# One core, a four-layer image network: the gate stage's maxima, block layout and inverse scale rewritten

**Profiler page.** The page is one execution under the profiler, slowest core; times in us unless marked ns, Lnnn a source line. Parts: engine busy times, 40 slices in busy tenths (PEclk is TensorE's granted clock), DMA queues, the critical chain, the costliest instruction groups (busy, mean ns, idle before and its releaser), DMA issues.

```text
span 1844.5 us, 26096 instructions
## 1 busy us (share of the span) xinstructions
PE 1665.9 (90%) x9320; PEld 1569.7 (85%) x9320; DVE 1256.7 (68%) x1792; ACT 462.8 (25%) x718; POOL 357.0 (19%) x246
## 2 busy tenths in 40 slices
PE   5968879899999997787769899999999999999994
PEld 4755757899999997787758788899999999999994
DVE  5988987777777775899967778645445455544453
ACT  2223233233343332333333333301111111110100
POOL 1232222222222212544553223010000000000000
PEclk7757677899999998888879999999999999999998
DMA  7335121000000000100000000021001011100899
GB/s 178 95 86 131 38 90 36 6 1 0 0 0 0 0 0 23 40 18 12 0 1 18 18 36 17 18 92 46 23 23 45 23 58 41 63 23 23 64 114 55
DMA packets 110793, 71.63 MB, mean 39 GB/s; under 512 B 74212, under 2 KB 102806, under 8 KB 110486
## 3 DMA queue, kind: packets, MB, share of 16 engines
q1 hardware_dynamic: 105943, 70.87, 19.1%
q10 hardware_dynamic: 4800, 0.09, 0.2%
HBM read 56.70 MB, written 16.19 MB: 40 GB/s over the span
## 4 chain that ended last, share of the span: by engine, by line
PE 73%; DVE 16%; issue 7%; ACT 2%; POOL 1%; DVEq 0%; ACTq 0%; POOLq 0%
PE bank L1447 33%; PE bank L1118 9%; PE bank L1108 9%; PE bank L1543 4%; PE bank L1271 3%; PE bank L780 3%; DVE S L1357 3%; DVE curh L357 2%; PE bank L277 2%; PE bank L764 2%; PE bank L1488 1%; PE bank L320 1%; PE bank L284 1%; PE bank L743 1%; DVE hh L1652 1%
## 5 line engine op out<-in xcount | busy, mean ns | idle before, releaser
L1447 PE MATMUL bank<-xhi,kwl 128*128 (+1 forms) x1024 | 349.5, 341 | 0.0
L1447 PE MATMUL bank<-xlo,kwh 128*128 (+1 forms) x1024 | 348.6, 340 | 0.0
L1447 PE MATMUL bank<-xhi,kwh 128*128 (+1 forms) x1024 | 348.3, 340 | 0.2 <-DVEq L1905 0.2
L1846 DVE TENSOR_TENSOR prod<-sgk,bank 128x392 f32<-128x392 f32 x128 | 72.0, 562 | 267.5 <-ACT sgk L1831 267.5
L1831 ACT ACTIVATE sgk<-bank 128x392 f32<-128x392 f32 x128 | 63.8, 498 | 531.6 <-PE bank L1805 288.9
L1447 PEld LDWEIGHTS bank<-xhi,kwh 128*128 128x128 f32 x1024 | 192.7, 188 | 0.5 <-issue 0.5
L1447 PEld LDWEIGHTS bank<-xlo,kwh 128*128 128x128 f32 x1024 | 192.5, 188 | 0.0
L1447 PEld LDWEIGHTS bank<-xhi,kwl 128*128 128x128 f32 x1024 | 192.2, 188 | 0.0
L1118 PE MATMUL bank<-HH,wq 128*128 128x392 f32 x512 | 184.4, 360 | 5.3 <-DVE HL L1183 5.3
L1108 PE MATMUL bank<-XH,wq 128*128 128x392 f32 x512 | 172.1, 344 | 3.0 <-DVE XH L963 3.0
L1118 PE MATMUL bank<-HL,wq 128*128 128x392 f32 x512 | 174.3, 340 | 0.0
(11 more groups left out here) (214 smaller groups left out, 3436.5 us busy)
## 6 DMA issues: line engine op xcount, KB each, us to landing
cwraw<-in_L_conv_conv_w SPq DMA_DIRECT2D x16, 576.0 KB, 3.9
kraw<-in_L_ffn_w_gate SPq DMA_DIRECT2D x16, 512.0 KB, 3.6
kraw<-in_L_ffn_w_up SPq DMA_DIRECT2D x16, 512.0 KB, 4.7
y_d<-XC SPq DMA_DIRECT2D x8, 784.0 KB, 3.9
fin<-y_d SPq DMA_DIRECT2D x8, 784.0 KB, 8.2
out<-fin SPq DMA_DIRECT2D x32, 196.0 KB, 14.0
X<-in_x SPq DMA_DIRECT2D x12, 392.0 KB, 6.3
raw<-in_L_ffn_up_kernel SPq DMA_DIRECT2D x8, 512.0 KB, 5.5
```

The costliest lines, as they stand in the source:

```text
L1447: mm = nc.tensor.matmul(dst, w(t), v(t), start=t == 0 and k == 0, stop=t == n - 1 and k == 2)
L1846: nc.vector.tensor_tensor(prod[:, f, :], sgk[:, f, :], banks[2 + f][:, 0:TC], ALU.mult).then_inc(k_prod, 1)
```

**Starting point.**

| | before |
|---|---|
| time, median of 3 runs | 1843.14 us (1841.04 to 1844.30) |
| the profiled execution: its time, its span | 1846.33 us, 1844.5 us |
| TensorE busy | 1665.9 us (90%) |
| VectorE busy | 1256.7 us (68%) |
| ScalarE busy | 462.8 us (25%) |
| GpSimd busy | 357.0 us (19%) |
| granted TensorE clock, mean | 0.914 |

**Task.**

```python
def _zpool(x, axis):
    return jnp.stack([jnp.mean(x, axis=axis), jnp.max(x, axis=axis)], axis=1)
...
g_hw = _gate(_zpool(x, 1), ...)       # mean and maximum over the channels
g_ch = _gate(_zpool(x, 3), ...)
g_cw = _gate(_zpool(x, 2), ...)
gate = (g_hw[:, None, :, :] + g_ch[:, :, :, None] + g_cw[:, :, None, :]) * (1.0 / 3.0)
return x * gate
...
def quantize_to_mxfp4(w, block_size=BLOCK_SIZE):      # blocks of 32 along K
    amax = jnp.max(jnp.abs(wb), axis=1, keepdims=True)
    exp = jnp.floor(jnp.log2(jnp.maximum(amax, 1e-30))) - 2.0
    scales = jnp.exp2(exp)
    x = wb / scales
    idx = jnp.digitize(jnp.abs(x), FP4_MIDS)
    q = jnp.sign(x) * FP4_GRID[idx]
    return (q, scales)
```

**Patch.** The maximum over the 4 channel tiles was one reduction over a strided view; it becomes two elementwise maxima of tile pairs. ScalarE writes a piece to SBUF with the index of its 128-column block innermost (8 values side by side), and TensorE reads its transposes back with that step of 8. The block maxima are taken from the PSUM bank instead of from the copy, so a piece's bank is written again only after that. The inverse scale is a bf16 found by subtracting the exponent from a constant instead of an f32 reciprocal, and both multiplications by a scale use views in which 8 bf16 values lie side by side.

```diff
-    inv = small("inv", [P, NBLK], F32)
+    inv = small("inv", [P, NBLK], BF16)
...
-    cmax = [early(f"cmax{j}", [P, TC], F32) for j in range(2)]
+    cmax = early("cmax", [P, 2, TC], F32)
...
# turn_piece
+        pe.wait_ge(sem("quant_step"), i * QSTEPS + 1)
# keep_turned
-        nc.scalar.activation(codes[u % RING][:], turned_bank[u % RING], ACT.Copy).then_inc(turned_kept, 1)
+        nc.scalar.activation(view(codes[u % RING], 0, [1, PW // P], [PW // P, P]),
+                             turned_bank[u % RING].rearrange("p (t k) -> p t k", k=P), ACT.Copy).then_inc(turned_kept, 1)
# turn_back
-            mm = nc.tensor.transpose(back_bank[u % RING][:, b * P:(b + 1) * P], codes[u % RING][:, b * P:(b + 1) * P], ident_b[:])
+            mm = nc.tensor.transpose(back_bank[u % RING][:, b * P:(b + 1) * P],
+                                     view(codes[u % RING], b, [PW // P, P]), ident_b[:])
# quant_largest
-        one.did(nc.vector.tensor_reduce(amax[:], codes[u % RING][:].rearrange("p (a b) -> p a b", b=32), AX.X, ALU.max,
+        one.did(nc.vector.tensor_reduce(view(amax, 0, [1, PW // P], [PW // P, P // 32]),
+                                        turned_bank[u % RING].rearrange("p (t a b) -> p t a b", a=P // 32, b=32), AX.X, ALU.max,
                                         apply_absolute_value=True))
# quant_scales
-        blocks = codes[u % RING][:].rearrange("p (a b) -> p a b", b=32)
+        y = view(codes[u % RING], 0, [256, 4], [8, 32], [1, 8])
+        scale = scl[:, u % RING, :].bitcast(U16)
         one.wait()
-        one.did(nc.vector.tensor_scalar(amax[:], amax[:], 1e-30, None, ALU.max))
+        one.did(nc.vector.tensor_scalar(scale, amax[:].bitcast(U16), 0x7F80, None, ALU.bitwise_and))
         one.wait()
-        one.did(nc.vector.tensor_scalar(scl[:, u % RING, :].bitcast(U16), amax[:].bitcast(U16), 0x7F80, None, ALU.bitwise_and))
+        one.did(nc.vector.tensor_scalar(scale, scale, LEAST_SCALE, None, ALU.max))
         one.wait()
-        one.did(nc.vector.reciprocal(inv[:], scl[:, u % RING, :]))
+        one.did(nc.vector.tensor_scalar(inv[:].bitcast(U16), scale, -1.0, float(0x7F00), ALU.mult, ALU.add))
         one.wait()
-        one.did(nc.vector.tensor_tensor(blocks, blocks, view(inv, 0, [1, NBLK], [0, 32]), ALU.mult))
+        one.did(nc.vector.tensor_tensor(y, y, view(inv, 0, [8, 4], [0, 32], [1, 8]), ALU.mult))
# quant_scaled
-        engine.tensor_tensor(blocks, blocks, view(scl, u % RING * NBLK, [1, NBLK], [0, 32]), ALU.mult
+        engine.tensor_tensor(y, y, view(scl, u % RING * NBLK, [8, 4], [0, 32], [1, 8]), ALU.mult
# turn_max reads cmax[:, j, ...] instead of cmax[j]; channel_max
-            nc.vector.tensor_reduce(cmax[j][:], XN[:, :, j * TC:(j + 1) * TC].rearrange("p t n -> p n t"), AX.X, ALU.max
-                                    ).then_inc(cmax_ready, 1)
+            columns = slice(j * TC, (j + 1) * TC)
+            nc.vector.tensor_tensor(cmax[:], XN[:, 0:2, columns], XN[:, 2:4, columns], ALU.max).then_inc(cmax_pairs, 1)
+            dve.wait_ge(cmax_pairs, n + 1)
+            nc.vector.tensor_tensor(cmax[:, j, :], cmax[:, 0, :], cmax[:, 1, :], ALU.max).then_inc(cmax_ready, 1)
```

More of the change, by code:

```diff
@@ L571, in quant_largest @@
         i = q * QP + u
-        one = Steps(dve, "quant_step", i * QSTEPS)
+        one = Steps(dve, "quant_step", (i + RING) * QSTEPS)
         dve.wait_ge(turned_kept, i + 1 + RING)
-        one.did(nc.vector.tensor_reduce(amax[:], codes[u % RING][:].rearrange("p (a b) -> p a b", b=32), AX.X, ALU.max,
+        one.did(nc.vector.tensor_reduce(view(amax, 0, [1, PW // P], [PW // P, P // 32]),
+                                        turned_bank[u % RING].rearrange("p (t a b) -> p t a b", a=P // 32, b=32), AX.X, ALU.max,
                                         apply_absolute_value=True))
@@ L579, in quant_scales @@
         i = q * QP + u
-        one = Steps(dve, "quant_step", i * QSTEPS + 1)
-        blocks = codes[u % RING][:].rearrange("p (a b) -> p a b", b=32)
+        one = Steps(dve, "quant_step", (i + RING) * QSTEPS + 1)
+        y = view(codes[u % RING], 0, [256, 4], [8, 32], [1, 8])
+        scale = scl[:, u % RING, :].bitcast(U16)
         one.wait()
-        one.did(nc.vector.tensor_scalar(amax[:], amax[:], 1e-30, None, ALU.max))
+        one.did(nc.vector.tensor_scalar(scale, amax[:].bitcast(U16), 0x7F80, None, ALU.bitwise_and))
         one.wait()
-        one.did(nc.vector.tensor_scalar(scl[:, u % RING, :].bitcast(U16), amax[:].bitcast(U16), 0x7F80, None, ALU.bitwise_and))
+        one.did(nc.vector.tensor_scalar(scale, scale, LEAST_SCALE, None, ALU.max))
         one.wait()
-        one.did(nc.vector.reciprocal(inv[:], scl[:, u % RING, :]))
+        one.did(nc.vector.tensor_scalar(inv[:].bitcast(U16), scale, -1.0, float(0x7F00), ALU.mult, ALU.add))
         one.wait()
-        one.did(nc.vector.tensor_tensor(blocks, blocks, view(inv, 0, [1, NBLK], [0, 32]), ALU.mult))
+        one.did(nc.vector.tensor_tensor(y, y, view(inv, 0, [8, 4], [0, 32], [1, 8]), ALU.mult))
+    LEAST_SCALE = float((127 - 100) << 7)
     def quant_codes(dve, q, u):
         i = q * QP + u
-        one = Steps(dve, "quant_step", i * QSTEPS + 5)
+        one = Steps(dve, "quant_step", (i + RING) * QSTEPS + 5)
         y = codes[u % RING]
-        blocks = y[:].rearrange("p (a b) -> p a b", b=32)
         bits = [t[:].bitcast(U16) for t in (y, mag, low)]
@@ L617, in quant_scaled @@
     def quant_scaled(eng, engine, q, u):
-        blocks = codes[u % RING][:].rearrange("p (a b) -> p a b", b=32)
+        y = view(codes[u % RING], 0, [256, 4], [8, 32], [1, 8])
         eng.wait_ge(signed, q * QP + (u + 1))
-        engine.tensor_tensor(blocks, blocks, view(scl, u % RING * NBLK, [1, NBLK], [0, 32]), ALU.mult
+        engine.tensor_tensor(y, y, view(scl, u % RING * NBLK, [8, 4], [0, 32], [1, 8]), ALU.mult
                              ).then_inc(coded_first if u == 0 else coded, 1)
     magnitude_coded, signed = sem("magnitude_coded"), sem("signed")
+    cmax_pairs = sem("cmax_pairs")
     def nb(c):
@@ L751, in turn_max @@
             for i in range(NT):
-                mm = nc.tensor.transpose(banks[1][0:TT, i * P:(i + 1) * P], cmax[j][:, i * TT:(i + 1) * TT], ident[:])
+                mm = nc.tensor.transpose(banks[1][0:TT, i * P:(i + 1) * P], cmax[:, j, i * TT:(i + 1) * TT], ident[:])
             mm.then_inc(cmax_turned, 1)
@@ L1061, in gate_vector @@
         last_gates = []
+        dve.sem_inc(sem("quant_step"), RING * QSTEPS)
         norm_start(0, 0)
```

**Predicted.** The gate stage's chain of waits was taken as mostly TensorE's, with VectorE at two places a quarter. Gains of 2.1 + 0.5 + 1.3 = 3.9 us, less half a microsecond, gave 1839.7 us, 8 in 10 between 1836.3 and 1844.0.

**Effect.** New time over old: 1.0079, so slower.

The changed kernel takes 1858.08 us (median of 4 runs, 1856.45 to 1859.79) against 1843.72 us before (4 runs, 1841.04 to 1845.70): a ratio of 1.0079, with a 95% interval of 1.0061 to 1.0096. It is 14.4 us slower.

A forecast was written before the change was run, and what follows sets the result against it.

The forecast's parts named there:

- half a microsecond taken off for strided copies and transposes: Gate stage: deduction from the 3.9 us gain for strided copies and transposes, half a microsecond in all.
- The way to a slower end that I named: Gate stage: transposes reading in steps of 8, half as long again at three places a quarter, add 6 us; about 1846 us.
- What VectorE gains by itself: Gate stage: shorter maxima, scale multiplications and reciprocal save VectorE about 5.8 us a quarter, 23 us in all, little on the path.
- The pairwise maxima: Gate stage: the channel maximum of 2.82 us becomes two elementwise steps of about 1.0 and 0.56 us; nothing gained on the path.
- The gain on the path: Gate stage: 2.1 + 0.5 + 1.3 = 3.9 us saved where VectorE lies on the chain of waits.
- The first part: First piece's multiplication back, on the chain ahead of TensorE's transposes: saves 0.53 us a quarter, 2.1 us in all.
- the second piece's saving: Second piece's multiplication in each quarter: 0.7 us saved, but beside TensorE's variance matmuls, so not counted.
- the second part: Gate sum at the quarters' ends: 0.25 us in each of two quarters (0.5 us), and about 1.3 us in the first.
- the 1.3 us forecast at the end of the first quarter: First quarter's end: gate sum began 1.1 us behind its sigmoid because VectorE was late; about 1.3 us comes off.

**Why the prediction was wrong.**

I forecast 1839.7 us, some 4 us faster; the kernel became 14.4 us slower. The main cause: ScalarE's copy of a weight piece of 128 x 1024 values from PSUM to SBUF, which the change makes write one bf16 value every 16 bytes, takes 4.75 us instead of 1.02 us, and two of the four copies of a quarter stand in ScalarE's order ahead of work that the whole stage waits for. With the copy alone made to write side by side again, and all else of the change kept, the kernel took 0.9994 times the time of the kernel before (0.9985 to 1.0004). With the stepped write alone put into the kernel before, it took 1.0086 times that time (1.0059 to 1.0113), as the whole change does (1.0079).

**The step that failed: half a microsecond taken off for strided copies and transposes.** I had put the two together and priced them as a detail, with no row behind the figure. The transposes were one: eight of them take 1.07 instead of 1.03 us. The copies were not. From the kernel that writes the copy side by side to the changed one, the end of the gate stage moves from 325.35 to 341.67 us, so 16.3 us stood where I had 0.5. About 5.2 us of that comes before the first normalisation, where two copies stand ahead of the first square and square root. The rest is cut at VectorE's small reciprocals, of which each of the stage's four quarters has two, one for each normalised chunk: 1.3 us lies between the two of a quarter, summed over the quarters, and 9.8 us in the rest of the quarters, where a copy delays the sigmoid and another the square root.

**The way to a slower end that I named** had the right place and much too small a price: 6 us, for transposes half as long again. It named ScalarE's stepped write beside them and gave it no price of its own. The copies became 4.7 times as long. The trace of before had a warning that I did not read. ScalarE's first step of a plane's gate writes 448 f32 values side by side for the first plane, and 28 bytes apart for the second:

```profile
161.14 0.72 ACT L900 ACTIVATE G<-bank,gbias,gscale 128x448 f32<-128x448 f32 x1 [16.16 <-PE bank L787]
...
166.83 1.17 ACT L900 ACTIVATE G<-bank,gbias,gscale 128x448 f32<-128x448 f32 x1 [2.04 <-PE bank L787]
```

By that row 1024 values would have cost about 1 us more, not 3.7; two-byte values in steps had no row at all, and such a price should have been left open and the range widened by it.

**What VectorE gains by itself** was right for quantization and wrong for the maxima. The scale multiplication went from 1.225 to 0.69 us and the inverse from 0.35 to 0.18 us, as forecast. The pairwise maxima, forecast at 1.56 us, took 2.73 us on average in the changed kernel and 3.65 us in the one that writes the copy side by side, against 2.83 us of the reduction: they wait for GpSimd (below). They are off the path, as forecast, so that this cost nothing that the runs show.

**The gain on the path** was forecast as 2.1 us from VectorE's multiplication of each quarter's first weight piece by its scale and 1.8 us at the ends of the quarters. It does not appear as time even where the copy is written side by side: the interval's lower end, 0.9985, leaves at most 2.8 us of 3.9.

The first part was larger than forecast: between the two small reciprocals of each quarter the kernel with the copy side by side needs 95.6 and 95.7 us in sum instead of 100.2 and 100.3, in two traces of each. I had put the second piece's saving off the path, because TensorE's variance matmuls run beside it. Before, they cover it in three of the four quarters, where they take 5.38 us. In the second quarter they took 3.04 us, and there the chain of waits of the kernel before already went through the second piece and not the first:

```profile
119.11 1.24 DVE codes L590
```

With the copy side by side the variance matmuls took 2.9 to 3.2 us in seven of the eight quarters traced, and the chain goes through VectorE's second piece in all seven. In the eighth they took 5.38 us, and that part became 0.5 to 0.6 us shorter, which is about the 0.53 us that the first piece alone was to bring.

Of the second part, the 1.3 us forecast at the end of the first quarter came for the most part, and more than that was lost beside it. VectorE was no longer late there: its first addition of the gate began 0.1 us behind the sigmoid that it needs, where it had been 1.1 us. But the sigmoid itself came later, and the rest of the quarters needs 197.9 to 198.8 us instead of 194.2 to 194.3. I had left TensorE's clock out. At the start of this part the 32 matmuls of the channel means take 2.93 us in the first quarter of the kernel before, and 5.49 us with the copy side by side; in the other quarters they take 5.49 us in both. The 28 convolution matmuls behind them take 9.1 to 10.2 us in a quarter before, and 9.8 to 10.6 us with the copy side by side. In seven of eight quarters traced with that copy the part between the reciprocals has a mean granted clock of 0.64 (a mean over two levels, 0.5 and 1.0 in the traces), where the kernel before has 0.57 to 0.63, and the part behind it 0.73 or 0.74, where before it was 0.73 to 0.78. So part of the time at the higher clock came to lie where the chain goes through VectorE anyway. That does not hold of every quarter: in the second the clocks were the same within 0.01 and a gain of 1.1 to 1.7 us stayed, and in the first quarter of one trace the first part kept its 0.57 and the part behind it was slower all the same. What sets the moment at which the clock rises was not tried.

**What to carry to other kernels.**

A layout that lets one engine read side by side makes another write in steps: price the writer too. ScalarE wrote the same 2 KB per partition in 1.02 us side by side and in 4.7 us with 16 bytes from value to value, and the cure was to turn the walk round: read PSUM in steps, write SBUF side by side, 1.02 us. Before a shorter instruction on the path is counted as time, look at the granted clock of the stretch behind it: here the 4.6 us saved where VectorE is on the path came with 3.6 to 4.6 us lost in the stretches behind, where TensorE's mean clock was lower in three of four quarters.

**What the runs showed of the hardware that was not expected.**

ScalarE's write of 1024 bf16 values took 1.02, 1.30, 2.45, 4.75 and 4.70 us with values 2, 4, 8, 16 and 32 bytes apart. Reading PSUM in steps of 256 bytes cost nothing (1018 ns both ways). In the one row of four-byte values the price was lower: 448 f32 values 28 bytes apart took 1.17 us in all, 2.6 ns each, where a bf16 value 16 or 32 bytes from the last took 4.6 ns.

VectorE's elementwise maximum of two SBUF operands waited for GpSimd, where the reduction of one operand did not. Timeline of the changed kernel:

```profile
139.43 0.97 DVE L1013 TENSOR_TENSOR cmax<-XN 128x784 f32<-128x784 f32 x1
...
139.48 3.21 POOL L871 TENSOR_TENSOR gate<-XN 128x1344 f32<-128x1344 f32 x1 [3.73 <-DVE XN L332]
...
140.44 2.67 DVE L1015 TENSOR_TENSOR cmax<-cmax 128x392 f32<-128x392 f32 x1
```

The second maximum takes 0.57 us where no GpSimd instruction runs beside it, but took 2.67 us here and ended 0.42 us behind GpSimd's instruction. The first one began 0.05 us ahead of GpSimd and was not held up; GpSimd's instruction took 3.21 us beside it, and 2.43 us in the kernel before. In the changed kernel with its copy written side by side the first maximum met GpSimd's 6.81 us addition and took 3.80 us, while in the kernel before the reduction took 2.81 us beside the same addition. The Trainium skill, SBUF — State Buffer, section SBUF: two separate sides, says that a VectorE operation with two SBUF inputs and a GpSimd operation that reads SBUF take a shared pair of ports in turn, each for the whole instruction; the trace agrees, with 2.67 us for 0.57.
